# A perceiver block on one core: another bank for the first output sum, a later split of half of W_V, later transfers of the MLP's weights

## The chip, the cores and the metric

The kernel runs on one core of a Trainium2 chip. The metric is the device time of one execution in microseconds (us). Engines are named as in the profile: PE is TensorE (PEld its weight loads), DVE is VectorE, ACT is ScalarE, POOL is GpSimd, SP is SyncE, which here only issues transfers. The profile is one execution on the chip, and its times count from the start of its span.

## The reference

Three layers with residuals over x (4 batches of 64 tokens, 256 wide): cross-attention to a context of 1024 tokens with a mask, a "cosine" linear attention with an MLP, and a mixture of 8 experts of which each token takes 2.

```python
def xattn(x, latents, mask):                 # x: context (4, 1024, 256), latents: layernorm(x)
    xn, ln_lat = layer_norm(x, g1, b1), layer_norm(latents, g2, b2)
    q = ln_lat @ Wq                          # 16 heads of 64
    k, v = split(concat([xn, ln_lat], 1) @ Wkv, 2)
    w = softmax(where(mask, (q*s) @ (k*s).T, -max))
    return (w @ v) @ Wout                    # (4, 64, 1024) @ (1024, 256)
def attn(x):
    y = layer_norm(x, ln1_w, ln1_b)
    x = x + cos_attention(y, W_Q, W_K, W_V, W_O)     # cumulative sums, causal
    y = layer_norm(x, ln2_w, ln2_b)
    return x + gelu(y @ W1 + b1) @ W2 + b2           # 256 -> 1024 -> 256
def ffn(x):                                          # 8 experts, top 2
    ...
x = x + xattn(ctx, layernorm(x), mask); x = x + attn(layernorm(x)); x = x + ffn(layernorm(x))
```

## The kernel before

Each engine has one instruction stream written out by hand; semaphores connect them, and an engine that waits holds up all that is behind the wait in its own stream. SP's stream is the order in which weights are transferred. PSUM has eight banks (`bank[0]` to `bank[7]`), and their reuse is written out by hand too.

**Context attention (`short_path`, taken when the unmasked keys fit a window of 256 a batch).** A program on DVE finds the window of each batch, and SP loads 256 keys a batch. The keys are normalized on DVE, turned on PE, scaled on ACT (`affine`, L1306) into `xt`, and split into a high and a low fp32r part: POOL casts the high part (`high_keys`, L555), DVE subtracts to get the low part (`split_keys`, L1631). W_K and W_V are split in the same way, in two halves each, the high half on ACT (`high_values_weight`, L1313), the low half on DVE (`split_values_weight`, L1636).

The projections are numbered in `PROJ`: number 0 to 3 are the latents' keys, 4 and 5 the first keys of batch 0, and the rest follow in the order of `FILL`, which gives each of eight rounds some K and V chunks. Projection n goes to bank 4 + n % 2; a K chunk (PE L735) is read by ACT (`read_keys`, L1322 and L1325), a V chunk (PE L744) by DVE (`read_values`, L1689). A projection may start when the one two places ahead of it has been read.

A round has two steps (pairs of heads of a batch). In a round PE does `scores` of both steps (L762, banks 0 to 3), the round's projections, `turn_probs` (L774) and `attend` (L796). DVE adds the mask and takes the minimum (`minima`, L1661), ACT the exponential (L1335), DVE the reciprocal of the sum (L1674), and POOL scales the probabilities (L583). In the last round DVE does the scaling itself (L1678). `attend` sums into `o_bank[b % 2]`, which is bank 6 for batches 0 and 2 and bank 7 for batches 1 and 3; ACT reads it (`read_attended`, `attn_ready`).

The order of the second half of W_V: ACT computes `Wv_high` behind `affine(2)`; DVE subtracts behind `split_keys(2)`, in front of `split_keys(3)` and of the first `minima`. It is first used by the third projection of round 1.

**End of the context attention.** `output_projection(tt, pairs)` (L695) multiplies by W_out, for token tile tt, into `bank[OUT_BANK[tt]]`. Tile 0 holds batches 0 and 1. Its first four head pairs are placed ahead of the last round's `turn_probs`. They write bank 4, so they wait until DVE has read the last V projection in that bank. Then come the last steps' `turn_probs` and `attend`, the other pairs of tile 0, and tile 1.

**Layer norm, self-attention and MLP.** DVE adds x and normalizes a tile (L1821, L1814 and L1558, the root on POOL), PE turns it into `z_bank`, which is bank 6 (`turn_z`, `zt_done`), and ACT reads it. PE then turns W_O, multiplies by aWV, and so on. The MLP's weights are `aW1` and `aW2`; PE waits for them in front of `mlp_first(0)` (L1065) and `mlp_second(0)` (L1072). SP issues `aW1` when the last projection is done and `aW2` when both output tiles are summed; the first expert's weights follow (L478, L481) when the self-attention's values are done.

Of the kernel before, what the change touches and what calls it, by code (L numbers as in the profile page):

```python
# [43 lines left out]
def perceiver_block(nc, t, out_x):  # L44

    B, L, D = t["x"].shape
# [8 lines left out]
    TT = TOK // P  # L55
# [16 lines left out]
    LAT_BANK = (1, 4)  # L72
    TURN_BANK = (2, 3, 6, 7)
    SMALL_ROUND = 1
    OUT_BANK = (4, 0)
    PRO = len(PRO_BANK)


# [22 lines left out]
    PROJ = [("k", "lat", g) for g in range(QUADS)] + [("k", 0, 0), ("k", 0, 1)]  # L101
# [15 lines left out]
    def nth(kind, until):  # L117
        return sum(c[0] == kind for c in PROJ[:until])
# [34 lines left out]
    with ExitStack() as ctx:  # L153
# [217 lines left out]
        proj_done, k_evac, v_evac = sem("proj_done"), sem("k_evac"), sem("v_evac")  # L371
# [37 lines left out]
        @block.sync  # L409
        def _(sp):  # L410
            sp.dma_start(x_tok[:], t["x"].rearrange("b l d -> (b l) d").rearrange("(t p) d -> p t d", p=P)).then_inc(ld_x, 16)
            sp.dma_start(mask_rows[:], t["mask_BxS2_bk0"].rearrange("b (c j) -> (b c) j", j=PIECE)).then_inc(ld_rows0, 16)
            for n in range(2):
                half = slice(n * INNER // 2, (n + 1) * INNER // 2)
                sp.dma_start(Wq[:, :, half], t["L0_xattn_Wq"][:, half].rearrange("(t p) n -> p t n", p=P)).then_inc(ld_wq[n], 16)
                sp.dma_start(Wk[:, :, half], t["L0_xattn_Wkv"][:, half].rearrange("(t p) n -> p t n", p=P)).then_inc(ld_wk[n], 16)

            def load_tokens(to, b, tiles, start):
                tokens = bass.ds(start, tiles * P)
                sp.dma_start(to[:, b, 0:tiles, :],  # L420
                             t["ctx_1024"][b, tokens, :].rearrange("(p t) d -> p t d", t=tiles)).then_inc(ld_ctx[b], 16)

            def load_mask(to, b, tiles, start):
                tokens = bass.ds(start, tiles * P)
                sp.dma_start(to[:, b, 0:tiles * P],
                             t["mask_BxS2_bk0"][b:b + 1, tokens].broadcast_to([P, tiles * P])).then_inc(ld_mask, 16)

            def load_values_weight():
                sp.dma_start(Wv[:], t["L0_xattn_Wkv"][:, INNER:2 * INNER].rearrange("(t p) n -> p t n", p=P)).then_inc(ld_wv, 16)

            def load_outputs_weight():
                sp.dma_start(mlp_b2_row[:], t["L0_attn_b2"].rearrange("(a d) -> a d", a=1).broadcast_to([P, D])).then_inc(ld_late, 16)
                sp.dma_start(e_b2[:], t["L0_ffn_b2"]).then_inc(ld_late, 16)
                sp.dma_start(Wout[:], t["L0_xattn_Wout"].rearrange("(t p) n -> p t n", p=P)).then_inc(ld_wout, 16)

            def load_self_attention():
                for d in range(DT):
                    sp.dma_start(aWV[:, d, :].rearrange("p (i h) -> p i h", i=NH),
                                 t["L0_attn_W_V"][:, d * P:(d + 1) * P, :].rearrange("i p h -> p i h")).then_inc(ld_awv, 16)
                sp.dma_start(aWO[:], t["L0_attn_W_O"].rearrange("(t p) h i -> p t (h i)", p=P)).then_inc(ld_awo, 16)  # L440

            sp.wait_ge(plan_ready, 1)
            with sp.If(sp.value_load(plan[0:1, B:B + 1], min_val=0, max_val=1) == 1):
                starts = []
                for b in range(B):
                    starts.append(sp.value_load(plan[0:1, b:b + 1], min_val=0, max_val=N - WINDOW))
                    load_tokens(keys, b, ST, starts[b])
                load_values_weight()
                for b in range(B):
                    load_mask(mask_u8, b, ST, starts[b])  # L450
                load_outputs_weight()

                sp.wait_ge(proj_done, at_proj("k", B - 1, QUADS - 1) + 1)
                load_self_attention()
                sp.wait_ge(proj_done, len(PROJ))
            with sp.Else():

                sp.wait_ge(pro_act, PRO)
                for row, name in ((g1_row, "L0_xattn_g1"), (b1_row, "L0_xattn_b1"), (g2_row, "L0_xattn_g2"), (b2_row, "L0_xattn_b2")):
                    sp.dma_start(row[:], t[name].rearrange("(a d) -> a d", a=1).broadcast_to([P, D])).then_inc(ld_rows, 16)  # L460
                load_values_weight()
                sp.wait_ge(full_done, F_X)
                for b in range(B):
                    load_tokens(xn, b, NT, 0)
                for b in range(B):
                    load_mask(mask_full, b, NT, 0)
                sp.wait_ge(lat_ready, 1)
                for b in range(B):
                    sp.dma_start(xn[0:L, b, NT, :], x1[b % 2 * L:(b % 2 + 1) * L, b // 2, :]).then_inc(lat_moved, 16)
                load_outputs_weight()  # L470
                sp.wait_ge(vp_done, HP)
                load_self_attention()
            sp.dma_start(aW1[:], t["L0_attn_W1"].rearrange("(t p) n -> p t n", p=P)).then_inc(ld_aw1, 16)
            sp.wait_ge(wout_done, TT)
            sp.dma_start(aW2[:], t["L0_attn_W2"].rearrange("(t p) n -> p t n", p=P)).then_inc(ld_aw2, 16)

            def load_first(e, k):
                sp.dma_start(eW1[k][:], t["L0_ffn_W1"].rearrange("e (t p) f -> e p t f", p=P)[e]).then_inc(ld_e1[k], 16)  # L478

            def load_second(e, k):  # L480
                sp.dma_start(eW2[k][:], t["L0_ffn_W2"].rearrange("e (t p) d -> e p t d", p=P)[e]).then_inc(ld_e2[k], 16)  # L481

            sp.wait_ge(av_done, TT)
            load_first(0, 0)
            sp.wait_ge(heads_done, TT)
            load_second(0, 0)
            sp.wait_ge(m1_done, FT)
            load_first(1, 1)
            sp.wait_ge(m2_done, 1)
            load_second(1, 1)  # L490
            with sp.Fori(1, NE // 2) as i:
                for k in range(2):

                    sp.wait_ge(eh_done, (i * 2 + k) * FT)
                    load_first(i * 2 + k, k)
                    sp.wait_ge(w2_free, i * 2 + (k - 1))
                    load_second(i * 2 + k, k)
            sp.wait_ge(acc_ready, 1)
            sp.dma_start(out_x.rearrange("b l d -> (b l) d")[0:P, :], acc[:, 0, :]).then_inc(st_out, 16)
            sp.wait_ge(st_out, 16 * TT)  # L500
# [147 lines left out]
        def _(pe):  # L648
# [59 lines left out]
            def short_path():  # L708
# [109 lines left out]
                        attend(2 * m)  # L818
                        attend(2 * m + 1)
                pe.wait_ge(ld_wout, 16)  # L820
                pe.wait_ge(attn_ready, 2)
                pe.wait_ge(v_evac, nth("v", len(PROJ) - 1))
                output_projection(0, range(HP // 2))
                turn_probs(STEPS - 2)
                turn_probs(STEPS - 1)
# [429 lines left out]
        def _(act):  # L1255
# [44 lines left out]
            def short_path():  # L1300
# [9 lines left out]
                def high_values_weight(n):  # L1310
                    half = slice(n * INNER // 2, (n + 1) * INNER // 2)
                    act.wait_ge(ld_wv, 16)
                    act.activation(Wv_high[:, :, half], Wv[:, :, half], ACT.Copy).then_inc(wv_high, 1)  # L1313
# [29 lines left out]
                for b in range(B):  # L1343
                    read_keys(b)
                    affine(b)
                    if b >= 1 and b < 3:
                        high_values_weight(b - 1)
                for n in range(QUADS, AHEAD):
                    read_keys(n)
                n = AHEAD  # L1350
                def read_turned(q, j):
                    wait(act, pv_done, q - 1)
# [201 lines left out]
        def _(dve):  # L1554
# [38 lines left out]
            def short_path():  # L1593
# [39 lines left out]
                def split_values_weight(n):  # L1633
                    half = slice(n * INNER // 2, (n + 1) * INNER // 2)
                    dve.wait_ge(wv_high, n + 1)
                    dve.tensor_tensor(Wv_low[:, :, half], Wv[:, :, half], Wv_high[:, :, half], ALU.subtract).then_inc(wv_low, 1)  # L1636
# [10 lines left out]
                split_keys(1)  # L1647
                split_values_weight(0)
                split_keys(2)
                split_values_weight(1)  # L1650
                split_keys(3)

                def minima(q):
# [39 lines left out]
                for m in range(ROUNDS):  # L1693
                    minima(2 * m)
                    minima(2 * m + 1)
                    inverse_sums(2 * m)
                    inverse_sums(2 * m + 1)
                    for fill in FILL[m]:
                        if fill[0] == "v":
                            read_values(n)  # L1700
                        n += 1
                    if m < ROUNDS - 1:
                        read_turned(2 * m)
                        read_turned(2 * m + 1)
# [340 lines left out]
```

## Time and profile before

| | |
|---|---|
| median of three runs | 238.13 us (237.93 to 238.43) |
| the profiled execution | 238.13 us, its span 236.3 us |
| busy in the span | PE 227.4, PEld 198.2, DVE 125.8, ACT 121.4, POOL 56.9 us |
| mean granted clock of TensorE | 0.995 |

The span is from the first to the last instruction; 1.83 us of the execution lie around it. The chain of waits is followed back from the last instruction, at each step to what released it, so it names the engine that set the time of each stretch. In a timeline, consecutive instructions of one kind are merged (x2 and so on), and a bracket gives the idle time of that engine in front of a row and what ended it. PE's matmuls are pipelined, so the end of one row overlaps the start of the next.

### The profile page before, as it was taken

Reading aid. Unit: us, or ns where it says so; the run is one execution under the profiler, and the core shown is the slowest. Engines: PE = TensorE matmul, PEld = TensorE weight load, DVE = VectorE, ACT = ScalarE, POOL = GpSimd, SP = SyncE. Lnnn points to the kernel's source line nnn. Section 1 sums busy time; section 2 is a strip of 40 time slices with the busy share of each in tenths; the row PEclk is TensorE's granted clock in tenths of the full one; section 3 lists DMA queues with packets and bytes.
Section 4 is the critical chain, followed back from the end, with each engine's and each line's share of the span. In section 5 each row is a group of like instructions: output and inputs, shape, how many; then the busy total and the mean of one; then the engine's idle time right before and its main releaser. Section 6 shows DMA issues by size and latency. Waiting matters only on the chain.

```text
span 236.3 us, 5254 instructions
## 1 busy us (share of the span) xinstructions
PE 227.4 (96%) x2032; PEld 198.2 (84%) x2032; DVE 125.8 (53%) x334; ACT 121.4 (51%) x278; POOL 56.9 (24%) x94
## 2 busy tenths in 40 slices
PE   7899899999999999998999999999999999999993
PEld 6799687879888888876874497999999999999992
DVE  3778845444543535456146634222557765868573
ACT  1448752435536151623343233575753878878770
POOL 1668470707154252510040001514000000000000
PEclk9999999999999999999999999999999999999998
DMA  5996000000000000094243332360056588988401
GB/s 127 339 311 217 6 0 3 0 3 0 3 0 3 1 3 3 11 276 165 96 148 77 137 89 91 116 241 0 3 161 196 185 268 263 342 286 276 164 0 47
DMA packets 20863, 27.51 MB, mean 116 GB/s; under 512 B 5464, under 2 KB 16480, under 8 KB 20832
## 3 DMA queue, kind: packets, MB, share of 16 engines
q1 hardware_dynamic: 20480, 26.88, 35.8%
q8 instruction: 19, 0.31, 0.6%
q10 hardware_dynamic: 352, 0.22, 0.3%
q14 instruction: 12, 0.10, 0.1%
HBM read 26.84 MB, written 0.26 MB: 115 GB/s over the span
## 4 chain that ended last, share of the span: by engine, by line
PE 83%; DVE 6%; DMA 3%; POOL 3%; ACT 1%; issue 1%; SPq 1%; DVEq 0%
PE bank L744 12%; PE bank L1124 11%; PE bank L735 8%; PE bank L1200 6%; PE bank L796 5%; PE bank L774 4%; PE bank L762 4%; PE bank L967 3%; PE bank L1065 3%; PE bank L695 3%; PE bank L1092 3%; PE bank L1099 3%; PE bank L1072 3%; PE bank L1206 3%; DMA keys<-in_ctx 2%; PE bank L1054 2%
## 5 line engine op out<-in xcount | busy, mean ns | idle before, releaser
L583 POOL TENSOR_SCALAR p_sb<-p_sb,rrec 128x320 f32<-128x320 f32 x28 | 29.9, 1085 | 44.3 <-DVE rrec L1674 44.3
L1335 ACT ACTIVATE p_sb<-s_sb,nmax_s 128x320 f32<-128x320 f32 x32 | 17.6, 552 | 17.8 <-DVE nmax_s L1661 17.8
L1124 PE MATMUL bank<-xg,eW 128*128 128x128 f32 x224 | 26.2, 275 | 0.0
L1124 PEld LDWEIGHTS bank<-xg,eW 128*128 128x128 f32 x224 | 25.6, 192 | 0.3 <-issue 0.3
L1354 ACT ACTIVATE pT<-bank 128x384 f32<-128x384 f32 x18 | 8.5, 492 | 26.1 <-PE bank L774 26.1
L1661 DVE CUSTOM_DVE_ANT_0 s_sb<-bank,neg_mask 128x320 f32<-128x320 f32 x32 | 13.8, 487 | 14.1 <-PE bank L762 14.1
L1516 ACT ACTIVATE hT<-bank,vec_cols 128x128 f32<-128x128 f32 x56 | 18.0, 364 | 3.2 <-PE bank L1124 1.6
L1960 DVE TENSOR_TENSOR eW_low<-eW,eW_high 128x2048 fp32r<-128x2048 f32 x7 | 16.0, 2292 | 4.5 <-ACT eW_high L1522 4.5
L1689 DVE COPY v_ctx<-bank 128x512 f32<-128x512 f32 x16 | 11.0, 691 | 13.7 <-PE bank L744 13.7
L735 PE MATMUL bank<-xT_high,Wk_high 128*128 128x256 f32 x80 | 17.4, 299 | 0.6 <-ACT kT L1322 0.6
L735 PE MATMUL bank<-xT_low,Wk_high 128*128 128x256 f32 x80 | 16.1, 283 | 0.0
L735 PE MATMUL bank<-xT_high,Wk_low 128*128 128x256 f32 x80 | 16.1, 283 | 0.0
L735 PEld LDWEIGHTS bank<-xT_high,Wk_high 128*128 128x128 f32 x80 | 12.4, 191 | 4.3 <-issue 3.4
L1522 ACT ACTIVATE eW_high<-eW 128x2048 fp32r<-128x2048 f32 x7 | 13.4, 1911 | 3.8 <-DMA eW<-in_L_ffn_W 3.8
L1988 DVE TENSOR_TENSOR h_low<-hT,h_high 128x512 fp32r<-128x512 f32 x14 | 9.7, 691 | 10.0 <-ACT h_high L1534 10.0
L744 PE MATMUL bank<-Wv_high,xT_high 128*128 128x512 f32 x40 | 13.0, 407 | 0.3 <-ACT kT L1325 0.3
L735 PEld LDWEIGHTS bank<-xT_high,Wk_low 128*128 128x128 f32 x80 | 12.4, 191 | 0.0
L735 PEld LDWEIGHTS bank<-xT_low,Wk_high 128*128 128x128 f32 x80 | 12.4, 191 | 0.0
L744 PE MATMUL bank<-Wv_low,xT_high 128*128 128x512 f32 x40 | 12.4, 391 | 0.0
L744 PE MATMUL bank<-Wv_high,xT_low 128*128 128x512 f32 x40 | 12.4, 391 | 0.0
L796 PE MATMUL bank<-pT,v_ctx 128*64 128x64 f32 x256 | 12.0, 223 | 0.1
L796 PEld LDWEIGHTS bank<-pT,v_ctx 128*64 128x64 f32 x256 | 11.1, 138 | 0.9 <-DVE pT L1667 0.7
(244 smaller groups left out, 490.6 us busy)
## 6 DMA issues: line engine op xcount, KB each, us to landing
eW<-in_L_ffn_W SPq DMA_DIRECT2D x16, 1024.0 KB, 5.3
aW<-in_L_attn_W SPq DMA_DIRECT2D x2, 1024.0 KB, 6.0
Wq<-in_L_xattn_Wq SPq DMA_DIRECT2D x2, 512.0 KB, 7.3
Wk<-in_L_xattn_Wkv SPq DMA_DIRECT2D x2, 512.0 KB, 8.4
keys<-in_ctx SPq DMA_DIRECT2D x4, 256.0 KB, 4.1
Wv<-in_L_xattn_Wkv SPq DMA_DIRECT2D x1, 1024.0 KB, 7.7
Wout<-in_L_xattn_Wout SPq DMA_DIRECT2D x1, 1024.0 KB, 8.7
aWV<-in_L_attn_W_V SPq DMA_DIRECT2D x2, 512.0 KB, 5.3
```

Of the source, the lines that this page charges most:

```text
L583: pool.tensor_scalar(here, here, rrec[:, n:n + 1], None, ALU.mult).then_inc(p_scaled, 1)
L735: last = pe.matmul(here[:, j * 2 * P:(j + 1) * 2 * P], w[:, d, hp * P:(hp + 1) * P], moving, start=(m == 0), stop=(m == len(terms) - 1))
L744: last = pe.matmul(here[:], x[:, d, at:at + P], w[:, d, cols], start=(m == 0), stop=(m == len(terms) - 1))
L796: last = pe.matmul(o_bank[b % 2][j * DH:(j + 1) * DH, hp * L:(hp + 1) * L], tiles[k][:, at:at + DH], pT[:, q % 2, j, k, side * L:(side + 1 ...
L1124: last = pe.matmul(bank[f % 4][:, 0:tokens], eW1[k][:, d, f * P:(f + 1) * P], tokens_in[:, d, :], start=(d == 0), stop=(d == DT - 1))
L1200: ins = pe.matmul(bank[7][:, 0:D], h_high[:, f, :], w[:, k, f, :], start=(w is eW2_high and f == 0), stop=False)
L1335: act.activation(p_sb[:, q % 2, b % 2, j, data_cols(b)], s_sb[:, n, :], ACT.Exp, bias=nmax_s[:, n:n + 1], scale=-1.0, accum_out=rsum[:, n: ...
L1516: act.activation(hT[:, k, f, 0:tokens], bank[f % 4][:, 0:tokens], ACT.Gelu, bias=vec_cols[:, col]).then_inc(eh_act, 1)
L1522: act.activation(eW2_high[:, k, :, :], eW2[k][:], ACT.Copy).then_inc(w2_high_ready, 1)
L1661: dve.tensor_tensor_reduce(s_sb[:, n, :], bank[n][:, 0:KEYS], neg_mask[:, b, :], 1.0, -MASKED, ALU.add, ALU.min, nmax_s[:, n:n + 1]).then_ ...
L1689: dve.tensor_copy(to, bank[4 + n % 2][:]).then_inc(v_evac, 1)
L1960: dve.tensor_tensor(eW2_low[:, k, :, :], eW2[k][:], eW2_high[:, k, :, :], ALU.subtract).then_inc(w2_low_ready, 1)
```

## The change

Bank 6 takes the place of bank 4 for the first output tile, and the wait in front of it changes with it: on ACT's third reading of the attended sums (batch 2, also bank 6) and no longer on DVE's reading of bank 4. The second half of W_V is split later on both engines: on ACT behind the reading of projections 4 and 5, on DVE behind the first round's four reciprocals. `aW1` is issued when the first tile of the first layer norm has been turned, `aW2` when the second has.

```diff
@@ -72,7 +72,7 @@
-    OUT_BANK = (4, 0)
+    OUT_BANK = (6, 0)
@@ -470,8 +470,9 @@
+            sp.wait_ge(zt_done, 1)
             sp.dma_start(aW1[:], t["L0_attn_W1"].rearrange("(t p) n -> p t n", p=P)).then_inc(ld_aw1, 16)
-            sp.wait_ge(wout_done, TT)
+            sp.wait_ge(zt_done, TT)
             sp.dma_start(aW2[:], t["L0_attn_W2"].rearrange("(t p) n -> p t n", p=P)).then_inc(ld_aw2, 16)
@@ -818,8 +819,7 @@
                 pe.wait_ge(ld_wout, 16)
-                pe.wait_ge(attn_ready, 2)
-                pe.wait_ge(v_evac, nth("v", len(PROJ) - 1))
+                pe.wait_ge(attn_ready, B - 1)
                 output_projection(0, range(HP // 2))
@@ -1343,10 +1343,11 @@
                 for b in range(B):
                     read_keys(b)
                     affine(b)
-                    if b >= 1 and b < 3:
-                        high_values_weight(b - 1)
+                    if b == 1:
+                        high_values_weight(0)
                 for n in range(QUADS, AHEAD):
                     read_keys(n)
+                high_values_weight(1)
@@ -1647,7 +1648,6 @@
                 split_keys(2)
-                split_values_weight(1)
                 split_keys(3)
@@ -1695,6 +1695,8 @@
                     inverse_sums(2 * m)
                     inverse_sums(2 * m + 1)
+                    if m == 0:
+                        split_values_weight(1)
                     for fill in FILL[m]:
```

## Rows read from the trace of the kernel before

**Rows 1.** The page: busy time by engine, and the chain's shares by engine.
```profile
PE 227.4 (96%) x2032; PEld 198.2 (84%) x2032; DVE 125.8 (53%) x334; ACT 121.4 (51%) x278; POOL 56.9 (24%) x94
...
PE 83%; DVE 6%; DMA 3%; POOL 3%; ACT 1%; issue 1%; SPq 1%; DVEq 0%
```

**Rows 2.** The chain of waits: start us, us, engine, tile, line.
```profile
28.20 0.68 DVE xT_low L1631
...
29.33 2.30 ACT p_sb L1335 x8
...
32.16 4.38 PE bank L744 x18
...
108.91 0.70 DVE v_ctx L1689
...
109.74 1.96 PE bank L695 x8
...
146.42 3.81 PE bank L1065 x32
```

**Rows 3.** Timeline of ACT from 24 to 32 us.
```profile
24.02 1.05 ACT L1313 ACTIVATE Wv_high<-Wv 128x1024 fp32r<-128x1024 f32 x1
24.97 0.65 ACT L1322 ACTIVATE kT<-bank 128x256 f32<-128x256 f32 x2
25.49 1.03 ACT L1306 ACTIVATE xt<-bank,gb_cols 128x256 f32<-128x256 f32 x2
...
27.39 0.60 ACT L1325 ACTIVATE kT<-bank 128x512 f32<-128x512 f32 x1 [0.38 <-PE bank L735]
...
31.53 1.06 ACT L1325 ACTIVATE kT<-bank 128x512 f32<-128x512 f32 x2
```

**Rows 4.** Timeline of PE from 24 to 32 us.
```profile
24.63 0.40 PE L735 MATMUL bank<-xT_high,Wk_low 128*128 128x256 f32 x2
25.67 0.50 PE L735 MATMUL bank<-xT_high,Wk_high 128*128 128x256 f32 x2 [0.65 <-ACT kT L1322]
...
27.29 1.53 PE L762 MATMUL bank<-kT,qT 64*64 64x320 f32 x16
...
31.49 0.40 PE L735 MATMUL bank<-xT_high,Wk_low 128*128 128x256 f32 x2
```

**Rows 5.** Timeline of POOL from 25 to 35 us.
```profile
25.36 0.60 POOL L555 CAST xT_high<-xt 128x512 fp32r<-128x512 f32 x1
26.59 0.61 POOL L555 CAST xT_high<-xt 128x512 fp32r<-128x512 f32 x1 [0.62 <-ACT xt L1306]
30.70 4.28 POOL L583 TENSOR_SCALAR p_sb<-p_sb,rrec 128x320 f32<-128x320 f32 x4 [3.50 <-DVE rrec L1674]
```

**Rows 6.** Single lines of code: duration ns min/median/max, first and last start us.
```profile
L572 POOL TENSOR_SCALAR neg_mask<-mask_u x4: 434/834/1367, 22.0 to 24.0; 128x256 bf16<-128x256 uint8 x4
...
L1636 DVE TENSOR_TENSOR Wv_low<-Wv,Wv_high x2: 1411/1540/1669, 23.7 to 26.6; 128x1024 fp32r<-128x1024 f32 x2
...
L1610 DVE TENSOR_TENSOR Wk_low<-Wk,Wk_high x2: 1194/1209/1224, 10.9 to 14.3; 128x1024 fp32r<-128x1024 f32 x2
```

**Rows 7.** Timeline of DVE at 33.85 us.
```profile
33.85 0.69 DVE L1689 COPY v_lat<-bank 128x512 f32<-128x512 f32 x1 [2.03 <-PE bank L744]
```

**Rows 8.** Timeline of PE, the last row before its idle time near 109 us.
```profile
108.09 0.61 PE L744 MATMUL bank<-Wv_low,xT_high 128*128 128x512 f32 x2
```

**Rows 9.** Timeline of SP: the issues of aW1 and of aW2.
```profile
109.24 0.37 SPq L473 DMA_DIRECT2D aW<-in_L_attn_W  x1
120.19 0.37 SPq L475 DMA_DIRECT2D aW<-in_L_attn_W  x1
```

**Rows 10.** The page: transfers by queue, and by issue with us to landing.
```profile
q8 instruction: 19, 0.31, 0.6%
...
aW<-in_L_attn_W SPq DMA_DIRECT2D x2, 1024.0 KB, 6.0
```

**Rows 11.** Busy us by engine in 190:205 (PE first), PE clock, DMA share, GB/s.
```profile
190.00:205.00 15.00, 15.00 (x129) 14.83 (x128) 10.04 (x13) 12.24 (x25) 0.00 (x0) 1.00 0.84 278
```

## The prediction

> **What bounds the kernel now.** I read the page's busy times first, then the chain of waits in order of time, then the timelines of single engines where the chain leaves TensorE. TensorE is busy for 96% of the span, and 83% of the chain is TensorE [rows 1]. So only a stretch in which TensorE stands still can give time, and whatever is taken from another engine elsewhere is worth nothing. The chain leaves TensorE at two places that this change touches. The reader is to see, in front, DVE's split of the keys at 28.20, ACT's exponentials at 29.33 and then the first V projection at 32.16 [rows 2]; and near the end of the context attention DVE's reading of V at 108.91, ahead of the first output matmul at 109.74 [rows 2]. From 109.74 on the chain is TensorE's but for the layer norms, whose waits count from TensorE's own results, so what is won ahead of them stays won.
>
> **The bank of the first output sum.** The last V projection starts its last pair of matmuls at 108.09 [rows 8]. Eighteen of them take 4.38 us [rows 2], 0.24 each, so TensorE could take its next instruction at 108.09 + 2 x 0.24 = 108.57. It takes it at 109.74 and does the four head pairs in 1.96 us. It waited for DVE's 0.70 us reading at 108.91 [rows 2], which in DVE's stream stands behind the four scalings of probabilities. With bank 6 that wait is gone. The new one, ACT's reading of batch 2, is done at the start of round 6, two rounds ahead, and W_out was issued with the context's weights. The gain is 109.74 - 108.57 = 1.17 us. What is late next: the matmuls end at 110.79 instead of 111.70, and the transposes behind them need DVE's scalings, which are done by 108.91, and later DVE's two V readings, done by 108.91 + 2 x 0.70 = 110.31, while `attend` comes only after the transposes. Nothing of DVE is left late. Bank 6 is also the bank of the turned layer norm, but TensorE turns only what DVE has read out of it, and no other engine writes it in between. Bounds: nothing, if another wait takes the place; 1.17, if all goes. I take 1.17.
>
> **The second half of W_V, on ACT.** `Wv_high` goes from 24.02 to behind the reading of projection 5. The reading of projection 3 then starts at 24.02 instead of 24.97, and `affine(3)` at 24.54 instead of 25.49, ending at 25.57 [rows 3]. TensorE waited 0.65 us for that reading ahead of projection 5 [rows 4]; it now ends at 24.67, but TensorE's last pair from 24.63 keeps its place until 24.87, so projection 5 starts 25.67 - 24.87 = 0.80 earlier. The reading of it goes from 27.39 to 26.59, ends at 27.19, and `Wv_high` (1.05) follows in 27.1 to 28.15. Behind it in ACT's stream stand the exponentials.
>
> **The second half of W_V, on DVE and POOL.** POOL casts the third batch's keys in 25.36 to 25.96 and, before, waited 0.62 us for ACT before the fourth [rows 5]. Now ACT is done at 25.57, so the fourth cast follows at once, 25.96 to 26.57. There `split_keys(2)` on DVE comes due at the same moment, and these two get in each other's way. What shows it: the two 1024-column splits of W_V took 1.411 and 1.669 us and those of W_K 1.194 to 1.224, and POOL's four equal mask instructions took 0.434 to 1.367 [rows 6]. The second W_V split began at 26.6 and ended at 26.6 + 1.67 = 28.27, and POOL's cast ended at 26.59 + 0.61 = 27.20 [rows 5]: the end is about 1.08 after the cast's end, the plain length less the 0.1 by which instructions overlap. So DVE stood until the cast was over. By the Trainium skill (SBUF — State Buffer, Who interferes with whom), a VectorE instruction with two SBUF inputs and a GpSimd instruction that reads SBUF exclude each other: the second one to start blocks until the first is done. By that rule, with which these rows agree, the front gives 1.14 us; if it did not hold here, 1.23.
>
> With the block, `split_keys(2)` (0.68, less the overlap) ends at 26.57 + 0.58 = 27.15 and `split_keys(3)` starts at 27.06 instead of 28.20. So the first minima, the exponentials (29.33 to 28.19, ACT being free at 28.15) and the reading of the next keys (31.53 to 30.39) all come 1.14 earlier, and the first V projection, which waits for that reading, starts at 32.16 - 1.14 = 31.02. TensorE's own limit: the projections ahead of it shift by 0.80, so their last pair starts at 31.49 - 0.80 = 30.69 and its place ends at 30.93. Without the block TensorE would set the time, 32.16 - 30.93 = 1.23. That is the upper end, and 1.14 the value that I take.
>
> **What the split meets in its new place.** DVE's last reciprocal needs the last exponential, 29.33 + 2.30 - 1.14 = 30.49 [rows 2], so the split is due at about 30.65. POOL then scales, 4.28 us for four [rows 5], from 30.70 - 1.14 = 29.56, one each 1.07: 29.56, 30.63, 31.70, 32.77 to 33.84. The second one starts as the split comes due. If POOL is first, the split starts after it and ends at 31.70 + 1.08 = 32.78. DVE's first reading of V was at 33.85 [rows 7], now 32.71: it is 0.07 late and ends at 33.47. The third V projection, which needs that bank, is due after twelve matmuls, at 31.02 + 12 x 0.24 = 33.9. So DVE has 0.4 us of cover, and a longer block would cost its excess over that. If the split is first it ends at 31.9 and there is no delay. POOL's other two scalings end at 35.0 at most; the transposes that need them start at 32.16 + 4.38 - 1.14 = 35.4 and take four groups. Cost: nothing. On ACT, DVE and POOL together the same instructions run as before.
>
> **The MLP's weights.** The issue of `aW1` goes from 109.24 to behind TensorE's first turn, which came at 120.19, and that of `aW2` from 120.19 to one turn later [rows 9]; both are about 2.3 us earlier with the gains. Each landed 6.0 us after its issue [rows 10], so both, and the first expert's weights queued behind them on SP, are there by about 136 even one after another. The first use is at 146.42 [rows 2], 144.1 after the gains: some 8 us of cover at the least. No compute instruction waited for `aW1` or `aW2`. I see no gain and no cost: TensorE is busy for 15.00 of 15.00 us in a stretch with the DMA engines at 0.84 [rows 11]. Bounds: a gain of 0.1, if the 109 to 115 stretch suffers from the transfer now, and a loss of 0.3, if the self-attention's does then; I take 0.
>
> **Sum.** 1.17 + 1.14 + 0 = 2.31 us. The profiled execution took 238.13 us (span 236.3, 1.83 around it), which is also the median of the runs. 238.13 - 2.3 = **235.8 us**, with its own range of 235.5 to 236.3 from the upper end in front, the bounds of the transfers and the spread of the runs (0.5).
>
> **Rivals.**
> *POOL keeps its turn.* If POOL's four scalings go through one after the other while the split waits, the split ends at 33.84 + 1.08 = 34.92, the reading of V at 35.61, and the third V projection starts 35.65 - 33.9 = 1.75 us late: 238.13 - 2.31 + 1.75 = 237.6. For it: the second scaling starts as the split comes due. Against it: in the mask stretch one POOL instruction took 1.367 us where the shortest took 0.434 [rows 6], so there DVE got its turn between two of POOL's.
> *Only one of the two stalls goes.* ACT now has `Wv_high` directly ahead of the exponentials, and the fourth scaling, the minima or another hand-over may take the front's gain; or the output sum meets a wait that I do not see. Then 238.13 - 1.17 = 237.0. For it: ACT is free only 0.04 us before the exponentials come due. Against it: every link of both is in the rows.
> *Neither goes,* because the chain's releasers are inferred: 238.1. TensorE's idle brackets speak against it [rows 4].
> *Slower: the code of the self-attention waits behind three megabytes.* Instructions come by the same DMA engines [rows 10], and from 118 on `aW1`, `aW2` and the first expert's weights would lie in front of a fetch just as all engines enter new code. One fetch behind one such transfer stands for up to 6.0 us [rows 10]: 235.8 + 6.0 = 241.8. It makes the kernel slower from a stand of 2.8 us on. Against it: the expert stage runs through new code with the DMA engines at 0.84 and TensorE does not stop [rows 11].
>
> **How the numbers follow.** Forecast 0.74; one stall only 0.10; POOL keeps its turn 0.07; neither 0.05; code fetch 0.04. The range of 235.3 to 237.1 takes in the forecast and one stall only, and leaves out the other 0.16. What a measurement can tell from no change is 0.2%, 0.48 us, so faster means under 237.65. The forecast and one stall only are faster, and of the 237.6 case half: 0.74 + 0.10 + 0.03 = 0.87, less for what I haven't thought of, 0.86. Same: the other half, neither, and a share of the unforeseen, 0.09. Slower 0.05.
>
> **What would show it.** Right: the stand of TensorE ahead of the first output matmul is gone and that matmul follows the last V projection; the first V projection starts near 31.0; the new split of W_V takes over 1.4 us beside POOL's scalings, and the third V projection has no idle time in front of it; the first MLP matmul comes near 144.1 without a wait for its weights. Wrong: idle time ahead of the third V projection (POOL's turn), a new wait on ACT ahead of the exponentials, idle time of TensorE from 118 to 130 (transfers), or a TensorE busy time that grows.

## The result, and the profile after

The changed kernel takes 235.23 us (median of 4 runs, 235.15 to 235.78) against 238.03 us of the kernel before (median of 4, 237.40 to 238.43): ratio 0.9886, interval 0.9865 to 0.9906. Forecast was 235.8, with a range of 235.3 to 237.1. The direction and the two terms that make up most of the gain came out; but the gain is 2.80 us by the medians and not 2.31, and the median lies 0.07 below the lower end of the range. The interval alone, 2.2 to 3.2 us of gain, would still allow 2.31; where the two part is read from the profiles below. The range was cut too close on the fast side, and one of the steps behind it, the one costed at nothing, was wrong.

The profiled execution of the changed kernel took 235.78 us, the longest of its four. Its span is 234.0, where the other three have 233.4 to 233.5. The page, to be read against [rows 1]: busy time and chain, by engine.

```profile
PE 226.8 (97%) x2032; PEld 198.4 (85%) x2032; DVE 125.7 (54%) x334; ACT 121.5 (52%) x278; POOL 58.0 (25%) x94
...
PE 94%; DVE 2%; DMA 1%; issue 1%; POOL 0%; DVEq 0%; SPq 0%; ACT 0%
```

No engine does less work than before. The chain has changed: 94% of it is TensorE where it was 83%, and DVE's share fell from 6% to 2%. The chain of waits (start us, us, engine, tile, line), the pieces that answer to [rows 2]:

```profile
27.89 3.07 PE bank L736 x24
30.95 4.18 PE bank L745 x18
...
104.38 2.99 PE bank L745 x12
107.37 1.73 PE bank L696 x8
109.10 1.31 PE bank L775 x12
...
112.18 5.38 PE bank L696 x24
117.56 0.22 PE bank L706 x2
117.77 2.06 PE bank L961 x32
...
143.59 3.81 PE bank L1065 x32
```

DVE's split of the keys, ACT's exponentials and DVE's reading of V no longer stand in it: the chain goes from TensorE's key projections straight into its V projections, and from the last V projection (L745) straight into the first output sum (L696). (The chain leaves off the overlap of neighbouring matmuls, so its starts lie 0.1 to 0.2 us behind those of the timelines.) The timelines of PE, ACT, DVE and POOL of the changed kernel, where they answer to [rows 3 to 5, 7, 8]:

```profile
30.55 0.40 PE L736 MATMUL bank<-xT_high,Wk_low 128*128 128x256 f32 x2
30.79 0.67 PE L745 MATMUL bank<-Wv_high,xT_high 128*128 128x512 f32 x2
...
106.75 0.62 PE L745 MATMUL bank<-Wv_low,xT_high 128*128 128x512 f32 x2
107.21 1.89 PE L696 MATMUL bank<-Wout,attnT 128*128 128x256 f32 x8
...
26.96 1.05 ACT L1313 ACTIVATE Wv_high<-Wv 128x1024 fp32r<-128x1024 f32 x1
27.90 0.55 ACT L1335 ACTIVATE p_sb<-s_sb,nmax_s 128x320 f32<-128x320 f32 x1
...
30.09 0.58 ACT L1325 ACTIVATE kT<-bank 128x512 f32<-128x512 f32 x1
...
25.59 1.67 DVE L1632 TENSOR_TENSOR xT_low<-xt,xT_high 128x512 fp32r<-128x512 f32 x2 [0.85 <-POOL xT_high L556]
...
30.30 1.21 DVE L1637 TENSOR_TENSOR Wv_low<-Wv,Wv_high 128x1024 fp32r<-128x1024 f32 x1
32.42 0.69 DVE L1689 COPY v_lat<-bank 128x512 f32<-128x512 f32 x1 [0.92 <-PE bank L745]
...
24.95 1.16 POOL L556 CAST xT_high<-xt 128x512 fp32r<-128x512 f32 x2
29.22 5.36 POOL L584 TENSOR_SCALAR p_sb<-p_sb,rrec 128x320 f32<-128x320 f32 x4 [3.11 <-DVE rrec L1674]
```

The PE rows have no bracket: TensorE does not stand ahead of the first V projection, nor ahead of the first output matmul (before: [1.03 <-DVE v_ctx L1689] there). The last row shows where the cost of the moved split went: onto POOL, whose four scalings take 5.36 us instead of 4.28 [rows 5], with nobody waiting for them.

The difference, place by place, from the starts of the same TensorE instructions in the two profiles:

| stretch | before | after | difference |
|---|---|---|---|
| start of the span to first V projection | 32.16 | 30.79 | -1.37 |
| first V projection to first output matmul | 77.58 | 76.42 | -1.16 |
| first output matmul to the last run of 24 (L696) | 4.97 | 4.90 | -0.07 |
| the run of 24 to the first turn (L706) | 5.48 | 5.28 | -0.20 |
| first turn to the issue of the output | 113.35 | 113.33 | -0.02 |
| sum: the issue of the output | 233.54 | 230.72 | -2.82 |

Two of the five were forecast, -1.14 and -1.17. The third, the fourth and a part of the first are what the forecast lacked. The 0.5 us by which this one profiled execution is longer than its three fellows lies behind the issue of the output (3.28 us to the end of the span, 2.76 before). It belongs to that execution: the kernel profiled once more (*e8_changed* below) issues its output at 230.64 and has a span of 233.2.

### The profile page after: what moved, and what is told of

Same layout as the page of the kernel before. It is cut to its first block, busy times and chain, and to the rows that moved or that the text cites. A ratio compares the mean times of both kernels' runs of the same rounds, so it can differ in the third digit from the quotient of the medians.

```text
span 234.0 us, 5254 instructions
## 1 busy us (share of the span) xinstructions
PE 226.8 (97%) x2032; PEld 198.4 (85%) x2032; DVE 125.7 (54%) x334; ACT 121.5 (52%) x278; POOL 58.0 (25%) x94
## 4 chain that ended last, share of the span: by engine, by line
PE 94%; DVE 2%; DMA 1%; issue 1%; POOL 0%; DVEq 0%; SPq 0%; ACT 0%
PE bank L736 13%; PE bank L745 12%; PE bank L1124 11%; PE bank L1200 6%; PE bank L797 6%; PE bank L775 4%; PE bank L763 4%; PE bank L967 3%; PE bank L1065 3%; PE bank L1092 3%; PE bank L677 3%; PE bank L696 3%; PE bank L1099 3%; PE bank L1072 3%; PE bank L1206 3%; PE bank L1054 2%
## 5 line engine op out<-in xcount | busy, mean ns | idle before, releaser
L584 POOL TENSOR_SCALAR p_sb<-p_sb,rrec 128x320 f32<-128x320 f32 x28 | 31.0, 1123 | 42.9 <-DVE rrec L1674 42.9
L1689 DVE COPY v_ctx<-bank 128x512 f32<-128x512 f32 x16 | 11.0, 691 | 13.7 <-PE bank L745 13.7
L745 PE MATMUL bank<-Wv_high,xT_high 128*128 128x512 f32 x40 | 13.0, 407 | 0.0
L745 PE MATMUL bank<-Wv_high,xT_low 128*128 128x512 f32 x40 | 12.4, 391 | 0.0
L745 PE MATMUL bank<-Wv_low,xT_high 128*128 128x512 f32 x40 | 12.4, 391 | 0.0
```

Source lines behind the costliest of these rows:

```text
L584: pool.tensor_scalar(here, here, rrec[:, n:n + 1], None, ALU.mult).then_inc(p_scaled, 1)
L745: last = pe.matmul(here[:], x[:, d, at:at + P], w[:, d, cols], start=(m == 0), stop=(m == len(terms) - 1))
L1689: dve.tensor_copy(to, bank[4 + n % 2][:]).then_inc(v_evac, 1)
```

## The experiments

Each experiment's ratio and its interval come from runs of the kernel before made beside it; the medians of those are 238.09 us for e1 to e4, 237.53 for e5, e6, e7 and e9, and 238.27 for e8, f1 and f2. A difference in us is one of medians, which can be some 0.4 us off what the ratio gives.

**One part at a time.** First each of the three parts alone, and two of them together.

*e1_split*: the two moves of W_V's second half alone.

```diff
-                    if b >= 1 and b < 3:
-                        high_values_weight(b - 1)
+                    if b == 1:
+                        high_values_weight(0)
                 for n in range(QUADS, AHEAD):
                     read_keys(n)
+                high_values_weight(1)
...
-                split_values_weight(1)
...
                     inverse_sums(2 * m + 1)
+                    if m == 0:
+                        split_values_weight(1)
```

> The later split of the second half of W_V alone. As forecast (DVE's key split, blocked by POOL's cast, sets the time): the first V projection comes 1.14 us earlier and the kernel is 1.1 us faster, 236.9. Second theory, from the rows of the changed kernel (there TensorE had no idle time at all in this stretch, and its first V projection came at 30.79 and not 31.02): TensorE's own stream sets it, the gain is 1.35 us, 236.7, and the idle time ahead of the first output matmul stays as it was. If the split gets in the way of POOL's scalings and of the reading of V: 0 to 0.3 us faster only, with idle time ahead of the third V projection.

Measured: 236.84 us, ratio 0.9948 (0.9929 to 0.9967), so 1.25 us. The first V projection comes at 30.68. From it to the first output matmul 77.52 us pass, as before.

*e2_bank*: the output sum's bank alone.

```diff
-    OUT_BANK = (4, 0)
+    OUT_BANK = (6, 0)
...
-                pe.wait_ge(attn_ready, 2)
-                pe.wait_ge(v_evac, nth("v", len(PROJ) - 1))
+                pe.wait_ge(attn_ready, B - 1)
```

> Bank 6 for the first output sum alone. As forecast: 1.17 us faster, 236.9, the first output matmul directly behind the last V projection. Second theory: 1.23, as the restart of the stream of matmuls is saved too. If 0.2 us more go at TensorE's entry into the code behind the context attention, and this has its cause in the stall at 109 us, then 1.45, 236.6, and the turn of the first layer norm follows the last output matmul without idle time.

Measured: 236.26 us, ratio 0.9929 (0.9902 to 0.9955), so 1.83 us by the medians and 1.1 to 2.3 by the interval, which does not part the three theories. In the profile the stretch to the first output matmul shrinks from 77.58 to 76.41 (1.17), the one behind it from 4.97 to 4.90, and the run of 24 now reaches the first turn after 5.28 and not 5.48: 1.44 in all. That is the third theory's number: the last 0.2 us went with the edit of the bank, though `aW1` was still transferred at its old place.

*e3_transfers*: the waits ahead of `aW1` and `aW2` alone.

```diff
+            sp.wait_ge(zt_done, 1)
             sp.dma_start(aW1[:], ...).then_inc(ld_aw1, 16)
-            sp.wait_ge(wout_done, TT)
+            sp.wait_ge(zt_done, TT)
             sp.dma_start(aW2[:], ...).then_inc(ld_aw2, 16)
```

> The later transfers of the MLP's weights alone. As forecast: no difference, within 0.1 us. Second theory (in the kernel before, TensorE's weight load of the first turned layer norm waited 0.43 us with no releaser and began 0.2 us late; in the changed kernel it did not; the transfer of aW1 lay over the stretch in which the code behind the branch is fetched): 0.2 to 0.3 us faster, 237.8, and the gap at 120.2 is gone. If the three transfers one behind another are late: slower, with a wait ahead of the first MLP matmul.

Measured: 237.62 us, ratio 0.9987 (0.9969 to 1.0004): no difference that can be told from none. But the same stretch, from the run of 24 to the first turn, is 5.29 here too. So the 0.2 us, which the second theory foretold here and the third one for e2, goes with either of two edits that seem to have nothing in common.

*e4_split_bank*: e1 and e2 together, the transfers as before.

> The changed kernel with the transfers where they were before. As forecast: as fast as the changed kernel, 2.3 us under the kernel before. Second theory: it lacks the 0.2 to 0.3 us of the entry into the code behind the branch, so 2.55 under the kernel before where the changed kernel has 2.8, and the gap ahead of the first turn is back. If the gap has its cause in the stall ahead of the output sum: 2.8, and no gap.

Measured: 235.53 us, ratio 0.9901 (0.9874 to 0.9928), with the output issued at 230.59, against 230.72 and (in *e8_changed* below) 230.64 of the whole change. With the other two parts in place the later transfers give nothing.

**The halves of the split.** *e7_dve_only* moves DVE's `split_values_weight(1)` alone, *e9_act_only* ACT's `high_values_weight(1)` alone.

> The kernel before, with DVE's half of the move alone (ACT's Wv_high stays where it was). By the forecast's working: TensorE still waits 0.65 us ahead of projection 5, the fourth cast on POOL stays behind ACT's late affine, so DVE's key split isn't blocked; the minima come 0.95 earlier, but TensorE's own stream ends at 31.73 where the first V projection started at 32.16: 0.3 to 0.43 us faster, 237.6. If DVE's split was the whole stall: 1.1 to 1.3 faster, 236.8.

Measured: 237.07 us, ratio 0.997 (0.9951 to 0.999), so 0.46 us by the medians and 0.7 by the ratio; the first V projection at 31.45 with no idle time in front of it. DVE's half takes DVE's chain away, and what is left is TensorE's own stream, held back by the wait for ACT (0.65 us in [rows 4], 0.29 in this run).

> The kernel before, with ACT's half of the move alone (DVE's split stays ahead of the last key split). DVE then waits for Wv_high, which ends near 28.1, and has its split (1.2) and the last key split (0.6) behind it: the minima start near 29.9 instead of 28.8, and with them the exponentials and the first V projection come 1.1 later: 1.1 us slower, 239.2. If the exponentials hide it: no difference.

Measured: 240.64 us, ratio 1.0115 (1.0078 to 1.0151): 3.1 us slower by the medians and 2.7 by the ratio, over twice what the forecast's working gave. The timelines of DVE and PE of this kernel, and its busy times by stretch (PE, PEld, DVE, ACT, POOL, then PE clock, DMA share, GB/s):

```profile
28.01 1.23 DVE L1637 TENSOR_TENSOR Wv_low<-Wv,Wv_high 128x1024 fp32r<-128x1024 f32 x1 [1.37 <-ACT Wv_high L1313]
29.16 0.68 DVE L1632 TENSOR_TENSOR xT_low<-xt,xT_high 128x512 fp32r<-128x512 f32 x1
...
33.11 0.79 PE L744 MATMUL bank<-Wv_high,xT_high 128*128 128x512 f32 x2 [2.19 <-ACT kT L1325]
33.69 1.05 PE L744 MATMUL bank<-Wv_high,xT_low 128*128 128x512 f32 x2
34.54 1.05 PE L744 MATMUL bank<-Wv_low,xT_high 128*128 128x512 f32 x2
```

```profile
33.00:34.00 1.00, 0.89 (x3) 0.79 (x4) 0.00 (x0) 0.54 (x2) 1.00 (x2) 0.82 0.00 0
34.00:35.00 1.00, 1.00 (x4) 0.71 (x4) 0.00 (x0) 0.00 (x0) 1.00 (x2) 0.50 0.00 0
...
37.00:38.00 1.00, 1.00 (x5) 0.76 (x5) 0.25 (x1) 0.00 (x0) 0.00 (x0) 0.97 0.00 0
```

The chain is as it should be: DVE stands 1.37 us for ACT's cast, the key split behind it starts at 29.16 and not 28.20, and the first V projection comes 1.0 us later than before. What was not foreseen is the second price. TensorE stood for 2.19 us in one piece, and then its granted clock was 0.50, its 1.2 GHz level, from 34 to 37: pairs of matmuls that take 0.62 us take 1.05. From the first V projection to the first output matmul 79.21 us pass instead of 77.58, 1.63 lost to the clock. A third part, 0.78, is in the stretch to the first turn, 6.26 instead of 5.48. The profiled execution is the slowest of the six (241.75, mean granted clock 0.990); the fastest took 239.08 with a mean granted clock of 0.998, so the price of the clock is not paid in full each time. So the two moves are one edit: ACT's half without DVE's is worse than neither.

**Whether the split leaves POOL its turn.** *e6_split_twice* puts a second subtraction of the same size ahead of the moved split, into W_q's place, which is free by then; its result is not used.

```diff
                     if m == 0:
+                        dve.wait_ge(wv_high, 2)
+                        dve.tensor_tensor(Wq[:, :, INNER // 2:INNER], Wv[:, :, INNER // 2:INNER], Wv_high[:, :, INNER // 2:INNER], ALU.subtract)
                         split_values_weight(1)
```

> The changed kernel, with the second half of W_V subtracted twice on DVE at the new place (the first time into the free place of W_q). In the changed kernel the split ran 30.30 to 31.51, unblocked, and POOL's second scaling stood for it; the first reading of V came due at 32.42, and the third V projection at 33.6. If DVE and POOL take turns: POOL's scaling goes in between the two, the second one ends at 33.8, the reading at 34.5, the third V projection stands 0.9 us, and the kernel is 0.9 slower than the changed one, 236.1. If DVE keeps its turn: the second one ends at 32.7, the reading at 33.4, and nothing is lost, 235.2, POOL's last scaling ending near 35.8 instead of 34.6 and the transposes waiting for it for 0.1 to 0.2.

Measured: 235.38 us, ratio 0.9903 (0.9879 to 0.9926), as the changed kernel. Timeline of DVE:

```profile
30.27 1.21 DVE L1700 TENSOR_TENSOR Wq<-Wv,Wv_high 128x1024 f32<-128x1024 f32 x1
31.40 1.22 DVE L1637 TENSOR_TENSOR Wv_low<-Wv,Wv_high 128x1024 fp32r<-128x1024 f32 x1
32.53 0.68 DVE L1689 COPY v_lat<-bank 128x512 f32<-128x512 f32 x1
```

Both run at full speed, back to back, and POOL's four scalings take 6.43 us in all: each subtraction adds 1.07 to 1.08 to the 4.28 of before. DVE does not give POOL a turn in between. The theory that they take turns falls here, though something like it stood in the mask stretch [rows 6]; why the two places differ stays open.

**The stretch before the first turn.** What do bank 6 and late transfers have in common? In the trace of the kernel before, the packets of the instruction queue (q8 in [rows 10]) near that place landed in the half microseconds that begin at 112.5, 115.5 and 117.0. The first is 2.8 us behind the first output matmul and in the middle of `aW1`'s data, which move from 110 to 113.5. With late transfers (e3) such a packet lands 0.6 us behind that matmul, and with bank 6 it comes ahead of `aW1`'s issue (107.0 in e2, 106.0 in e4). Theory: TensorE's code for the place where `short_path` ends and the common code goes on is fetched by the same DMA engines, and a megabyte in front delays it. Rival: the 0.2 us goes with the stall in front of bank 4's sum and not with a transfer. *e5_late_wo* tries it with the transfer of `aWO`, held back to 104.36 in the changed kernel.

```diff
-            def load_self_attention():
+            def load_self_attention(late=False):
...
+                if late:
+                    sp.wait_ge(s_done, 2 * STEPS)
...
-                load_self_attention()
+                load_self_attention(True)
```

> The changed kernel, with the transfer of W_O (aWO) issued behind the last round's scores (near 104.3 us) instead of 5 us earlier, so that it lies over the stretch near 105.5 us in which one packet of the instruction queue q8 lands. Theory of the code fetch (in the kernel before and with the later split alone, aW1 was in flight when this fetch came due; the packet landed 2.8 us behind the first output matmul, and the first turn came 5.42 to 5.48 us behind the last run of output matmuls instead of 5.28): the packet lands some 2 us later and the first turn's 0.14 to 0.2 us are back, so 0.2 us slower than the changed kernel. Rival (the gap belongs to something else in those two kernels): no packet effect on the turn, 5.28, and no difference. In both W_O is there by 112, ahead of its first use at 117.7.

Measured: 235.14 us, ratio 0.9894 (0.987 to 0.9917), the stretch 5.30. Inconclusive: the q8 packet landed at 104.0, ahead of the transfer, so nothing was put in its way. Two more put `aW1` itself where it should hurt, in the changed kernel with bank 6: *f1_aw1_turns* lets it go behind the last turned probabilities, *f2_aw1_sums* behind the last weighted sums.

```diff
-            sp.wait_ge(zt_done, 1)
+            sp.wait_ge(t_done, 2 * STEPS)      # f1;  f2: sp.wait_ge(pv_done, STEPS)
             sp.dma_start(aW1[:], ...).then_inc(ld_aw1, 16)
```

> The changed kernel with aW1 issued when the last round's probabilities are turned (near 110.3 us) instead of behind the first turn at 117.4. Its megabyte then lies over 111.5 to 114.5, in front of the two packets of the instruction queue that land at 112.5 and 114.0, the last ones ahead of the branch into the code behind the context attention. If a fetch stands behind a transfer in flight and TensorE then waits for its code: the packets land at 114 or later, the first turn comes 5.42 to 6.3 us behind the start of the last run of output matmuls instead of 5.28, and the kernel is 0.15 to 1.0 us slower than the changed one. If the gap belongs to the stall in front of bank 4's sum and not to the transfer: 5.28, and no difference.

> The changed kernel with aW1 issued when the last attended sums are done (near 112.0 us). Its megabyte lies over 113.2 to 116, in front of the packet at 114.0 alone, nearer to the branch. By the code fetch: that packet lands near 116, and the gap ahead of the first turn is larger than in the kernel with the issue at 110.3, 0.3 to 1.0 us. By the rival: no gap, no difference.

> The changed kernel once more, beside the two above. The profiled run of before spans 236.3 us and that of the changed kernel 234.0, 2.3 less, though the last output transfer is issued 2.82 us earlier in it; its three other runs have spans of 233.4 and 233.5. If the 0.5 us behind the last issue belong to that one execution: a span of 233.5 and a gain of 2.7 to 2.9 us here. If they belong to the kernel: 234.0 and 2.3.

Measured, with the changed kernel again on the same chip: f1 236.87 (0.9947, 0.9931 to 0.9963), f2 237.09 (0.9953, 0.9934 to 0.9971), e8 235.43 (0.9889, 0.9862 to 0.9915). Over half of the change's gain is lost by the place of one transfer: 1.44 and 1.66 us, more than the 1.0 that was expected at most. With bank 6 there is no stall in front of the sum, so the rival falls: the place of `aW1` alone is enough (and e3 has the stall, but not the cost). The chain of waits of f1:

```profile
110.48 1.69 PE bank L797 x48
112.16 5.38 PE bank L696 x24
117.54 1.28 issue
118.82 0.44 PE bank L706 x2
```

and of f2:

```profile
112.11 5.38 PE bank L696 x24
117.48 1.47 issue
118.95 0.44 PE bank L706 x2
```

TensorE stands 1.28 and 1.47 us ("issue": for nothing that the profile shows as a releaser) between the last matmul of `short_path` and the first one behind it, and there alone. It does not wait for its data. In f1 DVE has the tile that is to be turned ready at 116.28 + 0.41 = 116.69, ahead of the stand:

```profile
116.28 0.41 DVE L1559 TENSOR_SCALAR z_sb<-x,ln_mv,ln_r 128x256 f32<-128x256 f32 x1 [0.98 <-POOL ln_r L525]
...
118.82 0.44 PE L706 MATMUL bank<-ident,z_sb 128*128 128x128 f32 x2 [1.28 <-issue]
```

The transfers by queue (packets, MB, share) of f1 in the half microsecond from 114.5, when the data of `aW1` run out:

```profile
q8 instruction: 2, 0.03, 50.7%
q1 hardware_dynamic: 24, 0.03, 17.7%
```

The changed kernel has two packets there at 112.5 and 114.0, with no other traffic in those half microseconds; in f1 both land at the end of the megabyte, and take 50.7% of the DMA engines' time for this half microsecond where one alone takes 14% to 15%. Read in tenths of a microsecond, the changed kernel's two land at 112.6 and 114.4, both of f1 at 114.5, and those of f2 at 113.1 and 116.4: one of the two is some 2 us late in each.

Over all thirteen profiles the pattern holds. In the six in which such a packet lands among `aW1`'s data ahead of the first turn (before, e1, e7, e9, f1, f2) it is 5.42 to 6.92 us from the run of 24 to that turn; in the seven in which none does (the changed kernel, e2, e3, e4, e5, e6, e8) it is 5.28 to 5.30. What is shown is that the place of `aW1` sets the stand (f1, f2, e3). That the late packets are TensorE's own code is inferred, and two things do not fit a plain wait for them: the last one has landed 4.3 us (f1) and 2.5 us (f2) ahead of TensorE's first turn, where the changed kernel has 3.0 without a stand, and in the kernel before a packet is late by as much (2.9 us behind the first output matmul, 0.9 in e3) for a cost of 0.2. The trace does not say which engine a packet is for, so what fills the time between landing and the first turn stays open.

By the Trainium skill (Runtime: NRT & Kernel Launch, Instruction fetch mechanics), code comes in 16 KiB blocks by a DMA queue, and a taken branch to code outside the fetched blocks has to wait for its block. The trace agrees on the blocks, 19 packets making up 0.31 MB, about 16 KB each [rows 10]; the stand lies at the end of `short_path`'s branch, where such a wait would be, but no run here shows the wait itself.

## Why the prediction was right, and where it was wrong

**The bank: right, and a little more.** The stall went as worked out, 1.16 to 1.17 us, and nothing of DVE's is late next. (The prediction's end of these matmuls, 110.79, is a slip: 111.70 - 1.17 is 110.53. Nothing hangs on it.) Not in the sum were 0.07 us by which the matmul stream behind it runs closer when it does not start from a stand: 4.89 to 4.90 in every kernel with bank 6, 4.97 to 4.98 in every one with bank 4.

**The split on ACT, DVE and POOL: the mechanism right, the limit another.** ACT's steps came in the forecast order with `Wv_high` directly ahead of the exponentials. The block of DVE by POOL's cast took place too: both casts follow each other (24.95, 1.16 us for two) and DVE's two key splits take 1.67 instead of 0.68 each less the overlap. But the prediction took the DVE chain as the later one (31.02) and TensorE's own stream as an upper end that was not reached (30.93), a difference of 0.09 between two chains. In the runs TensorE's stream decided: no idle time from 23.55 on, first V projection at 30.79, while ACT's reading of the keys ended at 30.67. The rows point to a reason outside of the change. POOL's third cast, ahead of all that was moved, started at 25.36 in the profiled execution of before, at 25.09 and 25.03 in e2 and e3 with the same front, at 24.95 and 25.08 in the changed kernel. The execution on which the sum rests had a front some 0.3 us late on those engines. Over the three profiles with the old front (32.16, 32.03, 31.82) and the three first with the new one (30.79, 30.68, 30.75) the term is 32.00 - 30.74 = 1.26, not 1.14; e1 gives 1.25 by its times.

**The split's new place: cost nothing, as said, by the other of the two cases.** The prediction left open who would be first and worked out both. DVE was: 30.30, 1.21 us at full length and not the over 1.4 that was named as the sign of being right, and POOL's second scaling stood for it. The first reading of V even has 0.92 us of idle time in front. The rival *POOL keeps its turn* did not come about in any run with the split in this place; in e6 it was DVE that kept the turn. What POOL does with several instructions when it is first was not tried. At the split's old place the traces have both outcomes: W_V's second split took 1.67 beside a cast of 0.61 in the kernel before [rows 5, 6], and in e2, with the same code there, POOL was the one that stood:

```profile
26.34 1.22 DVE L1635 TENSOR_TENSOR Wv_low<-Wv,Wv_high 128x1024 fp32r<-128x1024 f32 x1
...
26.32 1.71 POOL L555 CAST xT_high<-xt 128x512 fp32r<-128x512 f32 x1 [0.63 <-ACT xt L1305]
```

By the Trainium skill (SBUF — State Buffer, Who interferes with whom), the order of issue decides who stands. The traces cannot confirm that here: POOL's recorded start is 0.02 us ahead of DVE's in both (26.59 and 26.61 before, 26.32 and 26.34 in e2).

**The MLP's weights: the step that failed.** "I see no gain and no cost" looked at the first use of the weights and at the stretch from 118 on. There it holds: from 118 to 130 the DMA engines now have a share of 0.81 and TensorE is busy for 11.96 of 12 us (as in the same work before, from 120.8 to 132.8), and nothing waits for `aW1` or `aW2`. But the prediction asked what the transfers would collide with in their new place, and not what they collide with in the old one. The old one lay ahead of the end of a branch and cost 0.2 us there (5.48 instead of 5.29, e3). The upper bound of 0.1 that the prediction gave to this was too small, and the gain is not tied to this edit: bank 6 brings it as well (5.28, e2), where the packet that otherwise meets `aW1`'s data lands ahead of its issue. That the cost is the fetch of TensorE's code is the likeliest reading, and not shown. So in the finished kernel the late transfers give nothing to be measured (e4). What they do is take away a risk of 1.4 to 1.7 us (f1, f2).

**The rival on code behind megabytes named a mechanism that may be at work, at the wrong place.** It expected the self-attention's code to stand behind three megabytes from 118 on; TensorE does not stand there. Against it the prediction set the expert stage, where TensorE runs at a DMA share of 0.84 [rows 11]. That argument covers code that runs straight on, and says nothing of a jump. The stand at the end of the branch, "issue" in the chain, is 0.37 us in e7 and 0.81 in e9, with bank 4 and `aW1` early, and up to 1.47 in f2.

**The sum.** 1.26 + (1.17 + 0.07) + 0.2 = 2.7 of the measured 2.80; forecast 1.14 + 1.17 + 0 = 2.31. Of the 0.5 that were missing, 0.2 are the old place of `aW1`, 0.1 the front, 0.07 the closer stream; the rest is no larger than the spread of the runs.

No version that beats the changed kernel came out of these runs: e5 (235.14) and e6 (235.38) are equal to it within their intervals.

## What to carry to other kernels

When a transfer is moved, look at what it collides with at both places, the old one included, and count the instruction queue among what it may collide with. A megabyte issued shortly before TensorE leaves a branch cost up to 1.47 us here, more than the 1.17 us stall that was being removed; behind that point the same transfer was free. And where two chains arrive within 0.1 us of each other, take the later limit from more than one profiled execution, or carry both into the range.

## What the runs showed of the hardware

A stand of 2.19 us of TensorE was followed by three microseconds at the lower clock (e9: 0.50 from 34 to 37), while the kernel before stands for 0.27 in the same place and for 1.03 ahead of the first output matmul, and the granted clock stays at 1.00 behind both: in that execution the price of the longer stand was 1.0 us of delay and 1.6 of clock. Of two instructions of DVE that block POOL, the second follows the first without a turn for POOL (e6: 1.21 and 1.22, POOL's four 6.43 instead of 4.28). And a packet of the instruction queue can land some 2 us late when a megabyte is in flight (f1: 114.5 instead of 112.6; f2: 116.4 instead of 114.4), in the same kernels in which TensorE stands at the end of the branch (1.28 and 1.47 us).
